# A decoder kernel whose sorted stages get most of their norm, turn and logits' input made in the last ticks of attention, with two quads of heads in shared result rows

## The chip, the cores and the metric

The kernel runs on one core of a Trainium2 chip. The metric is the device time of one execution in microseconds; less is better. The time of the kernel before is 877.23 us, the median of three runs (874.15 to 877.95).

The engines are called as the profile calls them: PE (TensorE's matmuls and transposes) with PEld (its weight loads), DVE (VectorE), ACT (ScalarE), POOL (GpSimd) and SP (SyncE, which issues DMAs). PEq and SPq are the engines' own sequencers.

## The reference

A decoder of two layers on x of 8 x 256 x 128 (2048 tokens of 128 numbers) with a context of the same shape. Every stage reads a norm of x and adds its result to x:

```python
x = x + _L0_attn_ref(_layernorm(x), ...)          # self-attention, 16 heads of 8, one key/value head
x = x + _L0_xattn_ref(_layernorm(x), ctx_1024, ...)   # attention over the context, with biases
x = x + _L0_ffn_ref(_layernorm(x), ...)           # 8 experts, two per token
x = x + _L1_attn_ref(_layernorm(x), ...)          # attention across the batch, and a dynamic conv
x = x + _L1_xattn_ref(_layernorm(x), ctx_1024, ...)   # attention over the context, relative bias
x = x + _L1_ffn_ref(_layernorm(x), ...)           # 8 experts, one per token
```

The two expert stages are what the change is about. In the first, `router_logits = x @ router_w.T`, the two best experts of each token are mixed by a softmax of their logits, and an expert is `gelu(x @ w1.T + b1) @ w2.T + b2`. In the second:

```python
skip = x
xn = _rms_norm(x, scale)                              # x is already a layer norm
ids = jnp.argmin(_dist2(xn, centroids), axis=-1)      # |xn|^2 + |c|^2 - 2 xn.c
a, g = jnp.split(xn @ up_w[e], 2, axis=-1)
out = (a * silu(g)) @ down_w[e]                       # for e = ids
return out + skip
```

## The kernel before

All of x stays on chip in `x_all`: 16 tiles of 128 tokens, two tiles for each of the 8 batches (the code calls a batch of 256 tokens a unit where the norm of the next stage is made). The stages follow one another behind a barrier: `self_cross` (self-attention of 8 batches and then cross attention of 8, so n = 16), the expert stage `ffn0`, `across`, `relative` (n = 8), and `ffn1`.

**Attention** (`attention_phase`, L172 to L719) takes its order from one list, `attention_steps(n)` (L130 to L169). Every engine walks the list and issues those steps that are its own, in that order, so a step that waits holds all later steps of its engine. One tick t is 16 heads. For each head the list has the scores of a head six places back (`SCORES_LAG`), the row maximum (`max`: matmul at L647, VectorE's reduction at L560), and the entries of the table `TICK` (L94 to L120): (head, step, distance to t, number). So in one tick VectorE reduces the maxima of batch t, ScalarE takes the exponentials of the scores (L505), TensorE multiplies the weights with V (`pv`, L683, four quads of four heads), and batches t+1 to t+3 are normed, turned and projected. `negm` and `read_negm` turn the maxima into mask rows, which SP writes by two DMAs into rows 96 and 97 of `stackQ` (L376); the scores of the batch need them (`s_mrows`).

The finish of a batch: two quads write their results into `outP`, each head in 32 rows, eight result numbers and one row sum; ScalarE copies the 128x512 block to `oT` (`ot`); TensorE transposes it (`fin`, L702); VectorE takes the reciprocal of the row sums and multiplies (`read_fin`, L575 and L579); then `ont`, `out` and the sum into x (`read_out`). `ot`, `fin` and `read_fin` happen twice per batch, for quads 0 and 1 and for quads 2 and 3. `qk` of a later batch waits for the first `read_fin` of an earlier one, since both use `miscB`. The last two ticks, t = n and t = n+1, have no maxima and no next batch: the drain.

**The start** of attention has warm matmuls (`WARM_FIRST`, `WARM_SECOND`, `WARM_THIRD`) on TensorE, the preparation of batches 0 and 1, then tick 0. In `self_cross` GpSimd clears V and fills the rows of ones once (`fill_ones`).

**The expert stages** (`sorted_ffn_phase`, L839 to L1555, called with `gated` False and True) begin with the front: VectorE's statistics in chunks of four tiles (`norm_stats`, L762, L765), GpSimd's inverse roots (six small steps, L75 to L80), VectorE's norm (L1242), in `ffn1` also the rms norm (L1252), TensorE's turn, ScalarE's copy, the logits' matmuls (L1436, for which the profile counts 32, two per tile), 40 idle transposes (`keep_warm`, L1443), and the picks of VectorE (L1312), which TensorE counts (L1449). In `ffn1` the distances need the squares that ScalarE takes (L1182). From the counts come the places of the tokens by expert; the token rows are then gathered by DMA (L1151), 36 more idle transposes bridge that, the experts' matmuls run (first step per tile: turn L1485 and ScalarE's `x_high` L1206), results are scattered (L1156) and gathered again. In `ffn1` GpSimd adds x and its norm (the skip) in four wide instructions (L1140).

**Across** (`across_phase`, L1558) has small rows for the relative bias, `relrow` and `pos`, of its own; its first ScalarE step is at L1798. `build_decoder` (L2138) strings the stages together.

## Time and profile before

| | before |
|---|---|
| median of three runs | 877.23 us |
| the profiled execution | 875.7 us |
| its span | 874.0 us |
| PE busy | 689.3 us (79%) |
| DVE busy | 572.5 us (66%) |
| ACT busy | 411.5 us (47%) |
| POOL busy | 421.2 us (48%) |

The span is the time from the first to the last instruction that the profile has; the execution's own time is 1.7 us more. By the timeline, `self_cross` fills the span to 297.9, `ffn0` follows, the first instruction of `across` comes at 470, `relative` takes 588.9 to 751.9, and `ffn1` the rest.

An engine's busy share is a mean over all stages. A stage of attention and the front of an expert stage have different limits, so the views below are read by stretch. A row of a timeline gives start, duration, engine and line, what is written from what, and in brackets how long the engine was idle before and what ended that. PEclk is the share of TensorE's full clock that was granted.

### The profile page before, as it was taken

The page shows a single profiled execution, that of the slowest core. Times are in us where ns is not written, and L with a number is a line of the kernel's source. Part 1 is how long each engine was busy: PE and PEld are TensorE (multiplying, and loading weights), DVE is VectorE, ACT ScalarE, POOL GpSimd, SP SyncE. Part 2 cuts the span into 40 slices and gives each one's busy share as a digit, 9 for nine tenths or more (in the row PEclk, how much of TensorE's full clock was granted, in tenths as well). Part 3 has the DMA queues.
Part 4 walks back from the last instruction along what each step waited for, and adds up shares of the span by engine and source line. Part 5 has one row for each costly group of instructions (what it writes and reads, how often), then busy time and mean ns, then how long its engine had stood idle before and what let it go on. Part 6 is the DMA issues. An engine that isn't in the chain of part 4 may idle for free. (4 is left out here: it accounts for less than half of the span.)

```text
span 874.0 us, 16329 instructions
## 1 busy us (share of the span) xinstructions
PE 689.3 (79%) x5559; PEld 494.0 (57%) x5572; DVE 572.5 (66%) x1288; ACT 411.5 (47%) x858; POOL 421.2 (48%) x504
## 2 busy tenths in 40 slices
PE   5899999999999466999941855766899999258871
PEld 4366666666665266788831435764466665147751
DVE  4677888778786347455546879965777884444643
ACT  5367677677777301655520530001367767121530
POOL 6434255355340144777744369704443530443774
PEclk9589999999999857999985989888699999758996
DMA  6343234554540010111141100005655530010114
GB/s 184 109 117 102 77 112 104 110 130 104 111 100 2 14 37 6 55 53 53 53 117 33 18 1 1 1 0 139 151 123 123 137 73 2 16 36 13 52 53 120
DMA packets 73149, 62.07 MB, mean 71 GB/s; under 512 B 10058, under 2 KB 65034, under 8 KB 72906
## 3 DMA queue, kind: packets, MB, share of 16 engines
q1 hardware_dynamic: 69102, 52.90, 24.6%
q0 software_dynamic: 3968, 8.13, 3.1%
q8 instruction: 48, 0.79, 0.4%
q14 instruction: 31, 0.25, 0.1%
HBM read 34.39 MB, written 26.18 MB: 69 GB/s over the span
## 5 line engine op out<-in xcount | busy, mean ns | idle before, releaser
L560 DVE TENSOR_REDUCE self_cross_mx<-self_cross_maxP 128x2 f32<-128x512 f32 x256 | 164.8, 684 | 51.9 <-PE self_cross_maxP L647 51.0
L505 ACT ACTIVATE self_cross_prob<-self_cross_scoresP 128x512 f32<-128x512 f32 x256 | 139.2, 604 | 27.5 <-PE self_cross_scoresP L669 26.4
L647 PE MATMUL self_cross_maxP<-stackK,stackQ 96*128 96x256 bf16 x512 | 103.9, 288 | 3.3 <-DVE self_cross_mx L560 2.1
L669 PE MATMUL self_cross_scoresP<-stackQ,stackK 98*128 98x256 bf16 x512 | 98.6, 277 | 4.5 <-DMA stackQ<-self_cross_mparts 4.4
L560 DVE TENSOR_REDUCE relative_mx<-relative_maxP 128x2 f32<-128x512 f32 x128 | 82.7, 685 | 27.5 <-PE relative_maxP L647 26.8
L505 ACT ACTIVATE relative_prob<-relative_scoresP 128x512 f32<-128x512 f32 x128 | 69.7, 601 | 15.4 <-PE relative_scoresP L669 14.8
L386 POOL TENSOR_TENSOR self_cross_parts<-self_cross_qk,self_cross_parts 128x512 bf16<-128x512 f32 x15 | 17.4, 1157 | 116.3 <-ACT self_cross_parts L475 60.1
L1156 POOL DMA_INDIRECT result_rows<-ffn_y,ffn_put x62 | 61.0, 984 | 21.9 <-issue 15.9
L683 PE MATMUL self_cross_outP<-self_cross_prob,Vp 128*32 128x256 f32 x1024 | 68.5, 385 | 1.5 <-ACT self_cross_prob L505 1.2
L1391 DVE TENSOR_TENSOR ffn_hlo<-ffn_hTP,ffn_hhi 128x512 fp32r<-128x512 f32 (+1 forms) x62 | 36.5, 589 | 46.8 <-ACT ffn_hhi L1223 46.8
L669 PEld LDWEIGHTS self_cross_scoresP<-stackQ,stackK 98*128 98x128 bf16 x512 | 44.7, 99 | 37.1 <-ACT self_cross_prob L505 14.2
L647 PEld LDWEIGHTS self_cross_maxP<-stackK,stackQ 96*128 96x128 bf16 x512 | 45.0, 101 | 29.4 <-DVE self_cross_mx L560 22.7
L647 PE MATMUL relative_maxP<-stackK,stackQ 96*128 96x256 bf16 x256 | 53.0, 294 | 3.2 <-DVE relative_mx L560 2.2
L1523 PE MATMUL ffn_yP<-experts_down,ffn_hhi 128*128 x202 | 55.0, 344 | 0.7 <-DVE ffn_hlo L1391 0.6
L669 PE MATMUL relative_scoresP<-stackQ,stackK 98*128 98x256 bf16 x256 | 48.3, 276 | 2.8 <-DMA stackQ<-relative_mparts 2.8
L1524 PE MATMUL ffn_yP<-experts_down,ffn_hlo 128*128 x202 | 44.9, 222 | 0.0
L1151 POOL DMA_INDIRECT ffn_xn<-token_rows,ffn_take x39 | 37.8, 970 | 14.4 <-issue 10.7
L683 PEld LDWEIGHTS self_cross_outP<-self_cross_prob,Vp 128*32 128x32 f32 x1024 | 26.7, 109 | 26.6 <-issue 9.7
L1093 POOL MEMSET ffn_power<- 128x16 f32 x2 | 0.2, 114 | 80.8 <-POOLq L57 80.8
L1523 PEld LDWEIGHTS ffn_yP<-experts_down,ffn_hhi 128*128 128x128 f32 x202 | 38.0, 188 | 1.3 <-issue 1.3
L1524 PEld LDWEIGHTS ffn_yP<-experts_down,ffn_hlo 128*128 128x128 f32 x202 | 38.7, 191 | 0.0
L1206 ACT ACTIVATE ffn_xhi<-ffn_xTP 128x128 fp32r<-128x128 f32 x62 | 17.2, 277 | 42.0 <-PE ffn_xTP L1485 41.5
(353 smaller groups left out, 1665.1 us busy)
## 6 DMA issues: line engine op xcount, KB each, us to landing
stackQ<-part_scratch SPq DMA_DIRECT2D x48, 192.0 KB, 3.4
part_scratch<-self_cross_parts SPq DMA_DIRECT2D x32, 192.0 KB, 2.4
stackK<-part_scratch SPq DMA_DIRECT2D x32, 192.0 KB, 4.7
part_scratch<-self_cross_parts SPq DMA_DIRECT2D x32, 128.0 KB, 2.1
self_cross_raw<-experts SPq DMA_DIRECT2D x8, 512.0 KB, 3.7
ffn_late<-result_rows SPq DMA_DIRECT2D x12, 256.0 KB, 4.5
part_scratch<-relative_parts SPq DMA_DIRECT2D x16, 192.0 KB, 2.7
relative_raw<-experts SPq DMA_DIRECT2D x8, 384.0 KB, 3.2
```

Source lines behind the costliest of these rows:

```text
L386: eng.tensor_tensor(parts[:, 1, :, :], qk32[:, :, :], parts[:, 0, :, :], ALU.subtract).then_inc(s_part, 1)
L505: act.activation(prob[q % 2][:, m % QUAD, :, :].rearrange("p b c -> p (b c)"), scoresP[m % SBANKS][:, :, :].rearrange("p b c -> p (b c)"), ...
L560: dve.tensor_reduce(mx[v % 2][:, :, k:k + 1], maxP[m % 2][:, :, :], AX.X, ALU.max).then_inc(s_max, 1)
L647: ins = pe.matmul(maxP[m % 2][:, c, :], stackQ[v % STACKS][0:ROWS_MAX, k, c * P:(c + 1) * P], stackK[v % STACKS][0:ROWS_MAX, head_of(v, k) ...
L669: ins = pe.matmul(scoresP[m % SBANKS][:, c, :], stackK[v % STACKS][:, head_of(v, k), c * P:(c + 1) * P], stackQ[v % STACKS][:, k, :], star ...
L683: ins = pe.matmul(outP[32 * g:32 * g + 32, k % 2, :], Vp[v % VBUFS][:, c, at:at + 32], prob[k % 2][:, g, c, :], start=(c == 0), stop=(c == ...
L1151: pool.indirect_dma_start(xg[i % GATHERS], None, xtab, bass.IndirectOffsetOnAxis(ap=take[:, i:i + 1], axis=0)).then_inc(s_gather[i % GATHE ...
L1156: pool.indirect_dma_start(ytab, bass.IndirectOffsetOnAxis(ap=put[:, i:i + 1], axis=0), y[i % YBUFS][:, :], None)\
L1206: act.activation(xhi[i % 2][:, :], xTP[i % 2][:, 0:P], ACT.Copy).then_inc(s_xhi, 1)
L1391: dve.tensor_tensor(hlo[i % 2][:, :], hTP[i % 2][:, 0:n_down * P], hhi[i % 2][:, :].bitcast(F32), ALU.subtract)\
L1523: pe.matmul(dst[:, 0:2 * P], hhi[i % 2][:, cols], both, start=(k == 0), stop=False, skip_group_check=True)
L1524: ins = pe.matmul(dst[:, 0:P], hlo[i % 2][:, cols], hi, start=False, stop=(gated and k == n_down - 1), skip_group_check=True)
```

## The change

**Result rows.** Each head's piece of V is now 32 columns: 16 empty, the 8 numbers and the one, and 7 empty. Read from one of two offsets (`SLOT`), it puts the head in the upper or the lower half of its 32 result rows; the second quad adds to the rows of the first, so all four quads fill one `outP`. `ot`, `fin` and `read_fin` happen once per batch. The heads are taken in the order of `turn_of`. `qk` now waits for `s_x`, the finished sum of the batch five before.

**Start.** V's clear and the rows of ones are shared between GpSimd and VectorE; the preparation of batch 1 moves into the first heads of tick 0 (`FIRST_TICK`); `WARM_THIRD` is 64.

**Drain.** A new object `Front` holds what the next expert stage needs. `DRAIN` is a table for the last two ticks, (tick, head, step, units): statistics, roots, norm, in `relative` the rms norm, turn and copy of units 0 to 5. The norm and its turned form lie in two `stackQ` buffers that are free by then. `fload` issues the load of the router's weights at the start of attention.

**Expert stage.** It begins with the logits' matmuls of units 0 to 5 (24 as the profile counts), two tiles each unit, makes units 6 and 7, and has fewer idle transposes. In `ffn1` the skip becomes one ScalarE instruction per tile, x (1 + r) - m r with two per-token operands, after the lanes.

**Across.** `relrow` and `pos` lie in `stackK`; ScalarE clears the two used `stackQ` buffers first, and SP waits for that (`s_cleared`).

The core of the diff:

```diff
-VW = HD + 1
-VCOLS = H * VW + 32
+PAIRS = NQUAD // 2
+SLOT = 16
+VW = 2 * SLOT
+VCOLS = SLOT + H * VW
...
-    (1, "fin", -2, 0),
...
-    (5, "read_fin", -2, 0),
...
-    (7, "ot", -2, 1),
+    (7, "ot", -2, 0),
...
-    (10, "fin", -2, 1),
-    (10, "read_fin", -2, 1),
+    (10, "fin", -2, 0),
...
-    (15, "ot", -1, 0),
...
-WARM_THIRD = 30
+WARM_THIRD = 64
+
+FIRST_TICK = (
+    (0, "norm"),
+    (0, "xnt"),
+    (0, "read_xnt"),
+    (1, "qk"),
+    (1, "read_qk"),
+    (2, "v"),
+    (2, "read_v"),
+    (2, "clear"),
+)
+
+
+DRAIN = (
+    (0, 1, ("fstat", range(0, 6))),
+    (0, 1, ("froot", range(0, 1))),
+    (0, 11, ("fnorm", range(0, 6))),
+    (1, 0, ("fstat", range(6, 7))),
+    (1, 0, ("froot", range(1, 2))),
+    (1, 0, ("fscale", range(0, 6))),
+    (1, 1, ("fturn", range(0, 2))),
+    (1, 1, ("fcopy", range(0, 2))),
+    (1, 3, ("fturn", range(2, 4))),
+    (1, 3, ("fcopy", range(2, 4))),
+    (1, 5, ("fturn", range(4, 6))),
+    (1, 5, ("fcopy", range(4, 6))),
+)
...
+    for kind in ("load", "weights_in", "fload"):
         add(kind, 0)
-    for kind in ("norm", "xnt", "read_xnt", "qk", "read_qk", "v", "read_v", "clear"):
-        add(kind, 1)
...
+            if t == 0:
+                for at, kind in FIRST_TICK:
+                    if at == h:
+                        add(kind, 1)
...
+        def turn_of(k):
+
+            return 8 * (k // 8) + 2 * (k % QUAD) + k // QUAD % 2
...
+                elif kind == "weights":
...
-                            pool.memset(t[:, :, :], 1.0).then_inc(s_vones, 1)
-                        pool.wait_ge(s_vones, VBUFS)
+                        for i in range(2):
+                            fill_v(pool, s_vones, i, i)
...
-                        act.wait_ge(s_vones, VBUFS)
+                    if v < VBUFS and first_load:
+                        act.wait_ge(s_vones if v < 2 else s_vones2, 2 * (v % 2) + 2)
...
+                if kind == "fstat":
+                    dve.wait_ge(s_x, n - B + v + 1)
+                    front_stats(dve, front, x_all, v)
+                elif kind == "fnorm":
+                    dve.wait_ge(s_scores, H * (n - 2))
+                    front_norm(dve, front, x_all, v)
+                elif kind == "fscale" and front.gated:
+                    front_scale(dve, front, v)
+                elif kind == "fcopy":
+                    dve.wait_ge(front.s_turn, v + 1)
+                    dve.wait_ge(s_scores, H * (n - 1))
...
+                    if first_load:
+                        for i in range(2, VBUFS):
+                            fill_v(dve, s_vones2, i, i - 2)
+                        fill_ones(dve, s_kones2, 2, 0)
...
+                elif kind == "fturn":
+                    if v >= 2:
+                        pe.wait_ge(front.s_xnT, v - 1)
+                    else:
+                        pe.wait_ge(s_max, H * n)
+                    front_turn(pe, front, v, maxP[v % 2][:, 0, :], ident)
...
-                    if v >= 4:
-                        pe.wait_ge(s_on, 2 * (v - 4) + 1)
+                    if v >= 5:
+                        pe.wait_ge(s_x, v - 4)
...
-                                        stackK[v % STACKS][:, head_of(v, k), c * P:(c + 1) * P],
-                                        stackQ[v % STACKS][:, k, :], start=True, stop=True)
+                                        stackK[v % STACKS][:, head_of(v, turn_of(k)), c * P:(c + 1) * P],
+                                        stackQ[v % STACKS][0:ROWS_ALL, turn_of(k), :], start=True, stop=True)
...
+                    if k == 0 and v >= 1:
+                        pe.wait_ge(s_oT, v)
+                    second = k % 2 == 1
                     for c in range(HALVES):
                         for g in range(QUAD):
-                            at = VW * head_of(v, QUAD * k + g)
-                            ins = pe.matmul(outP[32 * g:32 * g + 32, k % 2, :], Vp[v % VBUFS][:, c, at:at + 32],
-                                            prob[k % 2][:, g, c, :], start=(c == 0), stop=(c == HALVES - 1),
-                                            skip_group_check=True)
+                            at = VW * head_of(v, turn_of(QUAD * k + g)) + (0 if second else SLOT)
+                            ins = pe.matmul(outP[32 * g:32 * g + 32, k // 2, :], Vp[v % VBUFS][:, c, at:at + VW],
+                                            prob[k % 2][:, g, c, :], start=(not second and c == 0),
+                                            stop=(second and c == HALVES - 1), skip_group_check=True)
                     ins.then_inc(s_pv, 1)
...
-                    pe.wait_ge(s_oT, 2 * v + k + 1)
-                    if k == 0:
-
-                        if v >= 1:
-                            pe.wait_ge(s_x, v)
-                        else:
-                            pe.wait_ge(s_v, min(v + 4, n))
-                    else:
-
-                        pe.wait_ge(s_xnT, min(v + 5, n))
-                        pe.wait_ge(s_mlo, min(v + 2, n))
+                    pe.wait_ge(s_oT, v + 1)
+
+                    pe.wait_ge(s_xnT, min(v + 5, n))
...
+                    if v >= 1 and v + 4 >= n:
+                        pe.wait_ge(s_x, v)
...
+EARLY_UNITS = B - 2
+ROOTS = ((0, EARLY_UNITS), (EARLY_UNITS, 1), (EARLY_UNITS + 1, 1))
...
+def front_stats(dve, f, x_all, u):
+    for i in range(HALVES * u, HALVES * u + HALVES):
+        dve.bn_stats(f.bn[:, i, :], x_all[:, i, :]).then_inc(f.s_bn, 1)
+    dve.wait_ge(f.s_bn, HALVES * (u + 1))
...
+def front_root(pool, f, g):
+
+    first, count = ROOTS[g]
...
+    per = 2 if f.gated else 1
+    pool.wait_ge(f.s_stat, first + count)
...
+        pool.tensor_tensor(ms, f.mv[:, tiles, 1], f.rstd[:, tiles], ALU.mult).then_inc(f.s_ms, 1)
+        pool.wait_ge(f.s_ms, 2 * g + 1)
+        pool.tensor_tensor(ms, ms, f.rstd[:, tiles], ALU.mult).then_inc(f.s_ms, 1)
...
+    return 0 if u < EARLY_UNITS else u - EARLY_UNITS + 1
...
+    dve.wait_ge(f.s_stat, u + 1)
+    for i in range(HALVES * u, HALVES * u + HALVES):
+        ins = dve.tensor_scalar(f.xn[:, i, :], x_all[:, i, :], f.mv[:, i, 0:1], f.rstd[:, i:i + 1], ALU.subtract, ALU.mult)
+    ins.then_inc(f.s_xh if f.gated else f.s_norm, 1)
+
...
+    dve.wait_ge(f.s_newton, NEWTON_STEPS * 2 * (root_of(u) + 1))
+    dve.wait_ge(f.s_xh, u + 1)
+    for i in range(HALVES * u, HALVES * u + HALVES):
+        ins = dve.scalar_tensor_tensor(out=f.xn[:, i, :], in0=f.xn[:, i, :], scalar=f.rms[:, i:i + 1],
+                                       in1=f.scale_b[:, :], op0=ALU.mult, op1=ALU.mult)
+    ins.then_inc(f.s_norm, 1)
...
+                pool.tensor_scalar(stay[:, :], n.rstd[:, :], 1.0, None, ALU.add).then_inc(s_stay, 1)
+                pool.tensor_tensor(shift[:, :], n.mv[:, :, 0], n.rstd[:, :], ALU.mult).then_inc(s_stay, 1)
+                pool.wait_ge(s_stay, 2)
+                pool.tensor_scalar(shift[:, :], shift[:, :], -1.0, None, ALU.mult).then_inc(s_stay, 1)
             pool.memset(ones16[:, :], 1.0).then_inc(s_masks, 1)
...
-            if gated:
-                for c in range(CHUNKS):
-                    xt = x_all[:, CT * c:CT * c + CT, :]
-                    pool.wait_ge(s_xh, c + 1)
-                    pool.tensor_tensor(xt, xt, xn[:, CT * c:CT * c + CT, :], ALU.add).then_inc(s_skip, 1)
...
+            def copy_turn(u):
+                act.wait_ge(n.s_turn, u + 1)
+                act.activation(n.xnT[:, u * S:(u + 1) * S], hP[u % 2][:, 0:S], ACT.Copy).then_inc(n.s_xnT, 1)
+
             if gated:
-                squares(range(CHUNKS))
+                for u in range(EARLY_UNITS):
+                    squares(u)
+            for u in range(EARLY_UNITS, B):
+                copy_turn(u)
+            if gated:
+                for u in range(EARLY_UNITS, B):
+                    squares(u)
             else:
...
+            if gated:
+                act.wait_ge(s_stay, 3)
+                act.wait_ge(n.s_norm, B)
+                for c in range(CHUNKS):
+                    for i in range(CT * c, CT * c + CT):
+                        ins = act.activation(x_all[:, i, :], x_all[:, i, :], ACT.Identity, bias=shift[:, i:i + 1],
+                                             scale=stay[:, i:i + 1])
+                    ins.then_inc(s_skip, 1)
...
-            rest = range(1, CHUNKS)
-            norm_stats(dve, n, x_all, 0)
-            norm_stats(dve, n, x_all, 1)
-            norm([0], 0)
-            for c in range(2, CHUNKS):
-                norm_stats(dve, n, x_all, c)
+            last = B - 1
+            front_stats(dve, n, x_all, last)
+            front_norm(dve, n, x_all, last - 1)
             if gated:
-                rms_norm([0], 1)
+                front_scale(dve, n, last - 1)
             dve.tensor_reduce(every8[:, :], ident[:, :].rearrange("p (g e) -> p e g", e=E), AX.X, ALU.add).then_inc(s_every, 1)
+            front_norm(dve, n, x_all, last)
             if gated:
-                for c in rest:
-                    norm([c], 2)
-                    rms_norm([c], 3)
-            else:
-                norm(rest, 1)
+                front_scale(dve, n, last)
...
+            pe.wait_ge(n.s_in, n.n_in)
+            for u in range(EARLY_UNITS):
+                logits(u)
             if gated:
...
+            else:
+                pe.wait_ge(s_bias_in, 16)
+                pe.transpose(biasP[0:E * BK, 0:P], braw[:, :, :].rearrange("p e c -> p (e c)"), ident[:, :]).then_inc(s_bias_mm, 1)
+            for u in range(EARLY_UNITS, B):
+                front_turn(pe, n, u, hP[u % 2][:, 0:S], ident)
+                ins = logits(u)
             ins.then_inc(s_logit, 1)
...
-            keep_warm(40)
+            keep_warm(16 if gated else 30)
             pe.wait_ge(s_masks, 11 + 2 * HALF_G)
             pe.wait_ge(s_picks, 1)
...
-            keep_warm(36)
+            keep_warm(26 if gated else 36)
...
-        relrow = sb("relrow", [H, 5, S], BF16)
-        pos = sb("pos", [H, S], F32)
+        relrow = stackK[0][0:H, 0:5, :]
+        pos = stackK[1][0:H, 0:2, :].rearrange("p h q -> p (h q)").bitcast(F32)
...
+            sp.wait_ge(s_cleared, 2)
...
+            for t in dirty:
+                act.activation(t[0:ROW_M, :, :].rearrange("p h q -> p (h q)").bitcast(F32),
+                               ident[0:ROW_M, 0:1].to_broadcast([ROW_M, H * S // 2]), ACT.Copy, scale=0.0).then_inc(s_cleared, 1)
```

`front_stats`, `front_norm`, `front_scale` and `front_turn` do for one unit (two tiles) what the kernel before does for a chunk of four tiles: two `bn_stats` and two `bn_aggr`, two `tensor_scalar`, two `scalar_tensor_tensor`, two transposes.

## Rows read from the trace of the kernel before

**Rows 1.** windows: length, PE, PEld, DVE, ACT, POOL busy, clock, DMA share, GB/s

```profile
134.94:150.69 15.75, 15.56 (x157) 10.29 (x155) 13.07 (x31) 11.85 (x26) 8.08 (x13) 1.00 0.58 134
...
166.44:184.80 18.36, 16.76 (x157) 11.24 (x155) 13.25 (x30) 12.04 (x26) 8.07 (x13) 0.91 0.48 117
...
286.00:297.90 11.90, 7.00 (x74) 3.63 (x66) 1.86 (x6) 5.29 (x11) 0.01 (x1) 1.00 0.00 0
...
297.90:323.00 25.10, 11.11 (x49) 9.71 (x50) 12.31 (x49) 2.39 (x4) 11.54 (x30) 0.50 0.18 44
...
751.90:785.70 33.80, 11.52 (x51) 10.32 (x52) 17.77 (x65) 7.26 (x37) 19.48 (x48) 0.50 0.12 34
```

**Rows 2.** chain that ended last: start, us, engine, what

```profile
778.88 6.83 PE ffn_yP L1436 x32
```

**Rows 3.** timeline, ffn0: start, us, engine line, out<-in [idle before <-releaser]

```profile
327.91 0.29 DVE L1312 CAST ffn_picks<-ffn_picks 128x256 bf16<-128x256 f32 x1
...
330.18 0.28 PE L1449 MATMUL ffn_hTP<-ffn_ones,ffn_picks 128*128 128x128 bf16 x2
```

**Rows 4.** timeline, ffn1's front and its first expert tile

```profile
751.86 0.87 DVE L762 BATCH_NORM_STATS2 ffn_bn<-x_all 128x6 f32<-128x128 f32 x4 [1.05 <-PEq L57]
...
755.69 1.11 DVE L1242 TENSOR_SCALAR ffn_xn<-x_all,ffn_mv,ffn_rstd 128x128 f32<-128x128 f32 x4 [1.38 <-POOL ffn_rstd L80]
...
779.18 0.30 ACT L1182 ACTIVATE ffn_sq<-ffn_xs 128x128 f32<-128x128 f32 x1
...
788.48 0.23 DVE L1312 CAST ffn_picks<-ffn_picks 128x128 bf16<-128x128 f32 x1
...
791.80 0.22 PE L1449 MATMUL ffn_hTP<-ffn_ones,ffn_picks 128*128 128x128 bf16 x1
...
805.35 0.28 ACT L1206 ACTIVATE ffn_xhi<-ffn_xTP 128x128 fp32r<-128x128 f32 x1 [5.78 <-PE ffn_xTP L1485]
```

**Rows 5.** timeline, GpSimd's roots of 2 and of 12 tiles, first and last instruction

```profile
148.03 0.19 POOL L75 TENSOR_SCALAR self_cross_nt<-self_cross_mv 128x2 f32<-128x2 f32 x1
...
149.91 0.20 POOL L80 TENSOR_TENSOR self_cross_rstd<-self_cross_rstd,self_cross_nt 128x2 f32<-128x2 f32 x1
...
759.34 0.40 POOL L75 TENSOR_SCALAR ffn_nt<-ffn_mv 128x12 f32<-128x12 f32 x1 [0.53 <-DVE ffn_mv L765]
...
767.40 0.21 POOL L80 TENSOR_TENSOR ffn_rms<-ffn_rms,ffn_nt 128x12 f32<-128x12 f32 x1
```

**Rows 6.** timeline of one tick; last line: L376's landing times

```profile
135.82 1.15 SPq L376 DMA_DIRECT2D stackQ<-self_cross_mparts  x2
...
139.06 0.38 PE L669 MATMUL self_cross_scoresP<-stackQ,stackK 98*128 98x256 bf16 x2
...
139.29 0.25 DVE L575 RECIPROCAL self_cross_rec<-self_cross_miscB 128x16 f32<-128x16 f32 x1
...
139.57 0.29 DVE L579 TENSOR_TENSOR self_cross_on<-self_cross_miscB,self_cross_rec 128x128 f32<-128x128 f32 x1
...
143.66 0.47 PEld L702 LDWEIGHTS self_cross_miscA<-ident,self_cross_oT 128*128 128x128 f32 x4
...
DMA to landing us min/median/max: 1.8/1.8/3.7
```

**Rows 7.** timeline, last tick of relative, TensorE

```profile
740.78 0.61 PE L669 MATMUL relative_scoresP<-stackQ,stackK 98*128 98x256 bf16 x4
...
745.60 1.07 PE L683 MATMUL relative_outP<-relative_prob,Vp 128*32 128x256 f32 x16 [1.23 <-ACT relative_prob L505]
```

**Rows 8.** timeline, TensorE in the tick that a late DMA lengthened

```profile
171.65 0.61 PE L669 MATMUL self_cross_scoresP<-stackQ,stackK 98*128 98x256 bf16 x2 [1.60 <-DMA stackQ<-self_cross_mparts]
```

**Rows 9.** timeline, start of self_cross

```profile
18.18 0.42 SPq L346 DMA_DIRECT2D stackK<-part_scratch  x1
...
25.49 0.69 DVE L560 TENSOR_REDUCE self_cross_mx<-self_cross_maxP 128x2 f32<-128x512 f32 x1 [5.97 <-PE self_cross_maxP L647]
```

**Rows 10.** timeline, ScalarE's first instruction of across

```profile
476.30 0.60 ACT L1798 ACTIVATE across_xnT<-across_turnP 128x512 f32<-128x512 f32 x1 [31.03 <-PE across_turnP L2037]
```

261 lines of the change are left out of this document (146 added, 115 removed).

## The prediction

> **What bounds the kernel now.** I read the chain of waits first, to see which stages hold the end back, then the table of stretches to see how full each engine is there, then the timelines of those stretches. Three kinds of stage matter here.
>
> The two routing fronts (from the start of a sorted stage to the first matmul of its count) are serial chains on an almost empty chip. In ffn1 the front's first 33.8 us have TensorE busy for 11.5 and VectorE for 17.8, at a granted clock of 0.50, which is the 1.2 GHz level [rows 1]. The chain goes statistics, roots, norm, turn, 32 logits' matmuls in 6.83 us [rows 2], and then 40 idle transposes of 6.1 us, from 785.7, where the logits end, to the count, which stands behind them in TensorE's order [rows 2, 4]. The picks were ready at 788.7, and the count began at 791.8, as the transposes ended [rows 4], so 3 us of them are on the path. In ffn0 the picks were ready at 328.2 and the count began at 330.18 [rows 3], for the same reason.
>
> The attention ticks (one batch, 15.75 us) have TensorE busy 15.56 us at full clock [rows 1]. VectorE is full in the first half of a tick, TensorE in the second.
>
> The drains of attention (the last two ticks) have VectorE almost idle, because no row maxima are left to take. That idle time is where the change puts the norm.
>
> All times below are for the profiled execution: 875.7 us, of which 874.0 are its span. The median of the three runs is 877.2, so 1.5 us is added at the end.
>
> **ffn0's front.** Before, the count's first matmul starts 330.18 - 297.9 = 32.3 us after the stage starts [rows 1, 3]. After, only units 6 and 7 of eight are left. VectorE: statistics of unit 7, half of the 0.87 us row for four tiles plus half its aggregates and two hand-overs, 0.95. GpSimd: root of two tiles, 148.03 to 150.11, 2.1 us [rows 5], so 3.1. VectorE: norm of unit 7, two tiles at 1.11/4 = 0.28 [rows 4], 3.7. TensorE meanwhile: 24 logits' matmuls that wait for nothing. They cost 0.21 each at 1.2 GHz [rows 2], 5.1 us, or 2.6 at 2.4 GHz. In the trace the clock stayed at full through the last 11.9 us of the drain and was 0.50 in the front [rows 1], where TensorE had nothing to do for its first 3 us. Now it has 24 matmuls at once, so I take 2.4 GHz. Behind them the bias transpose (its input lands about 3 us in) and, twice, a turn of two transposes (0.24, half of the four in [rows 6]), a copy of about 0.4 (0.28 for 128 columns, [rows 4]) and four logits (0.44), with hand-overs of 0.1: 6.1 us. The route after it is unchanged, 4.85 us from the last logit, picks at 11.1. The warm transposes are now 30, from 6.1 to 9.6 at the full clock, and no longer last. Count at 11.4. Gain 32.3 - 11.4 = **20.9**. At 1.2 GHz the same chain gives logits at 9.3 and warm transposes until 14.7, a gain of 17.5.
>
> **ffn1's front.** Before: 791.8 - 751.86 = 39.9 us [rows 4]. After: GpSimd makes two roots for the last unit, 2 x 2.1 plus two products of 0.3, done at 5.8; VectorE's scale 6.4; turn and copy 7.2; logits 7.8. ScalarE has 12 squares first (0.30 each, [rows 4]: 3.6 us, hidden), but the last four come behind the last copy, so the distances wait until 8.5. Route from there 3.0 us (785.7 to 788.7, [rows 2, 4]) plus 0.3 of hand-over: count at 11.8, with 16 warm transposes (1.8 us) well clear. Gain **28.1**; at 1.2 GHz 27.2.
>
> The sum x + norm moves from GpSimd, four wide instructions, to ScalarE, 16 instructions between the last lanes and the first x_high. ScalarE was idle for 5.78 us just there [rows 4]. At the 0.30 of a square 16 cost 4.8 and nothing is late. If the cover were gone, each 0.1 us more per instruction would put 0.6 us on the path. The Trainium skill ("ScalarE: Activation LUTs", What ACT_TABLE_LOAD costs) says that every pointer operand adds about 93 ns; with two of them its formula makes 16 instructions cost about 6.2 us, and by it the first x_high would come 0.4 us late. No row before has two pointers. The sum goes by the row.
>
> **Attention ticks.** Gone per batch: one ScalarE copy of 128x512, four transposes (0.47 us of loads, [rows 6]), one reciprocal and one product (0.54 us from 139.29 to 139.83, [rows 6]). These stood in the VectorE-bound first half, and the qk matmuls, which waited for that product, now wait for something long done. Added: the remaining pair is twice as wide, about 0.16 us in the second half, where VectorE has gaps. Net between 0.3 and 0.55; I take 0.4. The PV matmuls keep number and size: the second quad accumulates where the first did, as the second half of keys already does. A new order of heads and 32 columns per head in V cost nothing on TensorE, whose loads were 32 columns before. 14 ticks of self_cross and 6 of relative are full: 20 x 0.4 = **8.0**. In the first drain tick the scores wait for the mask rows' DMA anyway, so nothing comes there.
>
> **Starts.** The preparation of batch 1 moves behind the first maxima and 34 more warm transposes fill the wait. One of batch 0's loads is issued at 18.18, and the first maximum is reduced at 25.49 after 5.97 us idle [rows 9]. With 1.8 us, the shortest landing in these rows [rows 6], and 1 us for the matmuls and the second load, the first could be 4.5 us earlier. Against that, norm, turn, qk and v of batch 1 then interrupt the maxima on both engines, batch 1's load is issued later and ScalarE's clearing falls on read_xnt of batch 2. I take 0 for self_cross and 1 for relative, which has no bias and no clearing: **1.0**, bounds -3 and +5. The wider V clears (three times the columns, half of them now on VectorE) lie in idle time: 5.97 us of it [rows 9].
>
> **Drains, the price.** After the negative maxima, 0.9 us into the tick (134.94 to 135.82, [rows 1, 6]), VectorE makes statistics of six units (about 4.5 us), GpSimd the roots, VectorE 12 norms at 0.28 (3.4 us). In self_cross the root takes half of the 8.3 us below, so the norms run about 9.5 to 13 us into a tick of some 11 and push read_out and fstat 6 behind them. The copies of turns 0 and 1 come behind those, and turns 2 and 3 wait for these copies in TensorE's order ahead of scores 14 and 15: **+0.8** before the last PV. In relative both roots of 12 tiles take 8.3 us (759.34 to 767.61, [rows 5]) and six fscales (3.5 us) come between fstat 6 and the copies. Turns 0 and 1 stand on TensorE right behind the scores of 740.78 [rows 7], but their scale is done only some 3.5 us later. Queued behind them are scores 12 to 15 and PV quads 2 and 3. The copies hold turns 2 to 5 a little more. The last PV, at 745.60 [rows 7], comes **+4.2** later; bounds 2.5 and 6. The wider read_fin at the end of each phase: **+0.3** together.
>
> **Across** clears two stacks on ScalarE first. ScalarE's first instruction there came at 476.30 after 31 us idle, 6.3 of them in this phase [rows 10]: hidden, 0. Two of them would have to pass 6 us to show. DMA: the router loads go ahead of the stage, the same in number.
>
> **Sum:** -20.9 - 28.1 - 8.0 - 1.0 + 0.8 + 4.2 + 0.3 = -52.7. 875.7 - 52.7 = 823.0, and with the 1.5 us to the median 824.5.
>
> **Rivals.**
> *A, the mask rows take the place of the removed work.* In a tick their DMA is issued from 135.82 to 136.97, lands 1.8 us after the second issue of about 136.4, so at 138.2, and the scores that need it start at 139.06 [rows 6]. Slack 0.8, and the tick's first half shrinks by 0.5. For it: landings up to 3.7 us [rows 6]. Against it: 0.3 us remain in the median. If it absorbs the 8 us: 832.5.
> *B, half clock in the fronts.* 3.4 + 0.9 us: 829.
> *C, more is saved.* The ticks give 0.55, the start its better bound, relative's drain only 2.5: 3 + 3.5 + 1.7 less: 816.
> *D, slower.* If the shorter first half makes TensorE wait for the mask rows in every tick and its clock falls there, each tick costs what the one late landing cost: a wait of 1.60 us and a mean clock of 0.91 in a tick of 18.36 us for 15.75, 2.6 us [rows 1, 8]. It decides from 52.7 us, 20 such ticks of 2.6, and there are 20 full ones; then the time is 877. One more in a drain makes it slower, about 880. The Trainium skill ("TensorE: Matmul & The Clock Gate", HAM oscillation) warns of just this pattern, a DMA wait in every round that drops the clock every round; the trace shows it once.
> *E, it doesn't do what it says:* six units' norms done but late, so that the next stage waits for the copies. The stage starts behind a barrier, so they would only lengthen the drain; at most the 7.4 us of logits and warm transposes stay: inside B.
>
> **Chances.** The forecast with its own bounds (818 to 829) 0.70, A 0.10, B 0.08, C 0.09, D 0.02, no change 0.01. The range reaches from C's end to A's: 815 to 833. This kernel's runs can tell about 0.5%, 4.4 us, from no change. Faster 0.97, same 0.01, slower 0.02.
>
> **What would show it.** Count's first matmul about 11.3 us (ffn0) and 11.8 us (ffn1) after the stage starts, granted clock near 1 there; ticks of 15.3 us with TensorE still over 98% busy; in relative's drain TensorE idle some 3.5 us ahead of the turns, released by VectorE's scale; ScalarE's 16 sums over before the first x_high. Wrong would be: a wait for stackQ's mask rows in each tick, a clock of 0.5 in the fronts, or a front whose last wait is one I haven't named (masks of GpSimd, token rows' DMA).

## The result, and the profile after

The changed kernel takes 837.51 us (median of 4 runs, 836.17 to 838.07); the kernel before took 875.93 beside it (4 runs). The ratio is 0.956, with a 95% interval of 0.953 to 0.959. The forecast was 824.5 with a range of 815 to 833: the sign is right, the size is not, and the time lies outside the range. By spans, 874.0 became 836.0: 38.0 us gained where the sum had 52.7.

The page of the changed kernel, its first lines:

```profile
span 836.0 us, 16127 instructions
## 1 busy us (share of the span) xinstructions
PE 692.5 (83%) x5500; PEld 487.1 (58%) x5500; DVE 566.2 (68%) x1257; ACT 406.9 (49%) x848; POOL 419.5 (50%) x522
```

TensorE has 59 instructions fewer, although 68 warm matmuls were added, and is busy 3 us longer than before. Its windows (columns as in [rows 1]): a steady cross tick, a steady tick of relative, the front of ffn0, the front of ffn1.

```profile
202.22:217.75 15.53, 15.41 (x153) 9.65 (x150) 12.78 (x29) 11.43 (x25) 8.07 (x13) 1.00 0.59 137
...
625.59:640.80 15.21, 15.21 (x153) 9.75 (x150) 12.27 (x24) 11.10 (x23) 7.00 (x7) 1.00 0.58 133
...
298.80:313.50 14.70, 13.54 (x62) 12.77 (x63) 6.51 (x25) 0.98 (x3) 7.62 (x23) 0.50 0.28 73
740.70:753.60 12.90, 11.72 (x53) 10.95 (x54) 5.79 (x23) 5.65 (x35) 7.04 (x32) 0.50 0.29 83
```

Both fronts run at 0.50 again, as in [rows 1], though TensorE is now busy for nine tenths of them. The steady ticks are 0.2 us (cross) and 0.5 us (relative) shorter.

The stretches, from the same marks in both timelines (a phase's first negative maxima, its last ones, the last sum into x, the first statistics of a stage, the count's first matmul), against the terms of the sum:

| stretch | before | after | change | forecast |
|---|---|---|---|---|
| self_cross: start to the first negative maxima | 40.40 | 43.86 | +3.5 | 0 |
| relative: the same, from its first statistics | 33.08 | 35.63 | +2.6 | -1.0 |
| ticks of self_cross, first to last negative maxima | 235.41 | 232.86 | -2.6 | -5.6 |
| ticks of relative | 106.95 | 104.71 | -2.2 | -2.4 |
| drain of self_cross, to the last sum | 21.02 | 21.03 | 0.0 | +0.95 |
| drain of relative | 21.79 | 25.08 | +3.3 | +4.35 |
| ffn0: start to count | 32.26 | 15.68 | -16.6 | -20.9 |
| ffn1: start to count | 39.94 | 13.16 | -26.8 | -28.1 |
| the rest (both stages behind their count, across) | | | +0.8 | 0 |

14.7 us are missing: 7.0 at the starts, 5.6 in the fronts, 3.2 in the ticks, 0.8 in the rest; the drains give 2.0 back.

**The start.** VectorE and TensorE in tick 0 of self_cross (start, duration, what, and in brackets the idle time before and its releaser):

```profile
22.26 0.69 DVE L624 TENSOR_REDUCE self_cross_mx<-self_cross_maxP 128x2 f32<-128x512 f32 x1 [4.52 <-PE self_cross_maxP L716]
...
25.85 0.69 DVE L624 TENSOR_REDUCE self_cross_mx<-self_cross_maxP 128x2 f32<-128x512 f32 x1 [1.21 <-PE self_cross_maxP L716]
...
28.40 0.69 DVE L624 TENSOR_REDUCE self_cross_mx<-self_cross_maxP 128x2 f32<-128x512 f32 x1 [1.34 <-PE self_cross_maxP L716]
...
43.86 0.40 DVE L629 TENSOR_SCALAR self_cross_mparts<-self_cross_miscA 16x256 bf16<-16x256 f32 x1
...
24.70 0.69 PE L681 MATMUL self_cross_miscA<-ident,self_cross_xn 128*128 128x128 f32 x2 [0.39 <-DVE self_cross_bo L609]
25.18 0.63 PE L716 MATMUL self_cross_maxP<-stackK,stackQ 96*128 96x256 bf16 x2
25.86 1.22 PE L697 MATMUL self_cross_miscB<-self_cross_xnT,self_cross_wq 128*128 128x256 f32 x2
26.88 1.06 PE L698 MATMUL self_cross_miscB<-self_cross_xnT,self_cross_wk 128*128 128x256 f32 x2
```

The first maximum comes 3.2 us earlier than in [rows 9], within what I had reckoned possible. But then the next three maxima come one at a time, 3.6, 2.6 and 2.2 us apart, between the steps of batch 1's preparation, at half clock (a pair of projections takes 1.06 us, in a steady tick 0.59). From the first maximum to the negative maxima it takes 21.6 us for 14.9 before. Before, the same steps lay in the 6 us in which the load was awaited.

**The front of ffn0**: the 24 early logits' matmuls, the last logits read, the 30 idle transposes, the picks, the count.

```profile
299.02 5.26 PE L1562 MATMUL ffn_yP<-ffn_front_rT,stackQ 128*128 128x8 f32 x24 [1.72 <-PEq L59]
...
308.55 0.29 DVE L1441 COPY ffn_lg<-ffn_yP 128x128 f32<-128x128 f32 x1 [6.05 <-PE ffn_yP L1562]
...
308.30 6.38 PE L1584 MATMUL ffn_yP<-ident 128*128 128x128 f32 x30
...
313.07 0.29 DVE L1448 CAST ffn_picks<-ffn_picks 128x256 bf16<-128x256 f32 x1
...
314.51 0.27 PE L1590 MATMUL ffn_hTP<-ffn_ones,ffn_picks 128*128 128x128 bf16 x2
```

24 matmuls take 5.26 us where I had 2.6, and they stand ahead of the turns of the last two units. Logits are complete 9.7 us after the stage's start (298.83), where the sum said 6.1 at full and 9.3 at half clock. Then the idle transposes last 6.4 us, where the half-clock sum had 5.4 (9.3 to 14.7), and count waits for them, 1.15 us beyond the picks (313.36).

This mark differs from run to run though the code of the front is the same. In runs 1, 2 and 5 below, which don't touch ffn0's front, count came at +14.73, +15.25 and +14.71 us after the stage's start for +15.68 here. What differs is when the clock came back within the idle transposes: 13.5, 14.6 and 13.5 us after the start there, 15.4 here.

**The drain of relative**: VectorE's scales, and TensorE's turns behind the scores of 726.10, with the last PV.

```profile
726.10 0.61 PE L738 MATMUL relative_scoresP<-stackQ,stackK 98*128 98x256 bf16 x4
728.67 0.93 PE L1005 MATMUL relative_maxP<-ident,stackQ 128*128 128x128 f32 x4 [1.96 <-DVE stackQ L997]
...
733.78 1.07 PE L753 MATMUL relative_outP<-relative_prob,Vp 128*32 128x256 f32 x16 [0.44 <-ACT relative_prob L553]
...
727.91 3.31 DVE L997 SCALAR_TENSOR_TENSOR stackQ<-stackQ,ffn_front_rms,ffn_front_scale_b 128x128 f32<-128x128 f32 x12 [0.19 <-issue]
```

The mechanism is the one forecast: TensorE idle, released by VectorE's scale (2.0 us, forecast 3.5). The last PV comes 19.1 us after the last negative maxima, 16.6 before [rows 7]: +2.6, the lower end of my bounds. The finish behind it took 0.7 us longer than before: VectorE's wider read_fin, and from 737.5 on half clock under the last matmuls.

**The tick.** TensorE's waits for mask rows in all of the changed kernel (us in total, times, longest):

```profile
PE self_cross_scoresP L738 <- DMA stackQ<-self_cross_mparts: 4.7, 4, 1.9
...
PE relative_scoresP L738 <- DMA stackQ<-relative_mparts: 2.5, 2, 1.3
```

The kernel before had 4.4 (5 times) and 2.8 (twice). So neither rival A nor D took place: the late landings are as rare and as long as before.

### The profile page after: what moved, and what is told of

It reads as the page before. It is cut to its first block and busy times, and to the rows that moved or that the text cites. A ratio compares the mean times of both kernels' runs of the same rounds, so it can differ in the third digit from the quotient of the medians.

```text
span 836.0 us, 16127 instructions
## 1 busy us (share of the span) xinstructions
PE 692.5 (83%) x5500; PEld 487.1 (58%) x5500; DVE 566.2 (68%) x1257; ACT 406.9 (49%) x848; POOL 419.5 (50%) x522
## 5 line engine op out<-in xcount | busy, mean ns | idle before, releaser
L436 POOL TENSOR_TENSOR self_cross_parts<-self_cross_qk,self_cross_parts 128x512 bf16<-128x512 f32 x15 | 17.3, 1154 | 118.8 <-ACT self_cross_parts L523 56.6
L1296 POOL DMA_INDIRECT stackQ<-token_rows,ffn_take x62 | 60.0, 968 | 23.5 <-issue 17.1
L738 PEld LDWEIGHTS self_cross_scoresP<-stackQ,stackK 98*128 98x128 bf16 x512 | 44.4, 99 | 37.5 <-ACT self_cross_prob L553 13.5
L716 PEld LDWEIGHTS self_cross_maxP<-stackK,stackQ 96*128 96x128 bf16 x512 | 42.8, 101 | 38.9 <-DVE self_cross_mx L624 28.8
L1910 POOL TENSOR_TENSOR across_cproduct<-across_vS,across_taps 128x1024 f32<-128x1024 f32 x16 | 33.8, 2133 | 4.6 <-PE across_convP L2254 4.5
L1378 ACT ACTIVATE ffn_h<-ffn_hP 128x512 f32<-128x512 f32 x39 | 23.3, 598 | 24.9 <-PE ffn_hP L1642 24.9
```

The source lines that it names most:

```text
L716: ins = pe.matmul(maxP[m % 2][:, c, :], stackQ[v % STACKS][0:ROWS_MAX, k, c * P:(c + 1) * P], stackK[v % STACKS][0:ROWS_MAX, head_of(v, k) ...
L738: ins = pe.matmul(scoresP[m % SBANKS][:, c, :], stackK[v % STACKS][:, head_of(v, turn_of(k)), c * P:(c + 1) * P], stackQ[v % STACKS][0:ROW ...
L1296: pool.indirect_dma_start(xg[i % GATHERS], None, xtab, bass.IndirectOffsetOnAxis(ap=take[:, i:i + 1], axis=0)).then_inc(s_gather[i % GATHE ...
L1378: act.activation(h32[i % 2][:, :], hP[i % 2][:, :], ACT.Gelu).then_inc(s_h, 1)
L1910: pool.tensor_tensor(cproduct[m % 2][:, :, :].rearrange("p s (h d) -> p s h d", d=HD), vS[:, :, half, :].rearrange("p s (h d) -> p s h d", ...
```

## The experiments

All are the changed kernel with the edit shown, except the sixth. Ratios are to the kernel before, run on the same chip.

**1. Batch 1 prepared ahead of tick 0.**

```diff
-WARM_THIRD = 64
+WARM_THIRD = 30
...
-            if t == 0:
-                for at, kind in FIRST_TICK:
-                    if at == h:
-                        add(kind, 1)
...
+    for kind in ("norm", "xnt", "read_xnt", "qk", "read_qk", "v", "read_v", "clear"):
+        add(kind, 1)
```

> The changed kernel with one part undone: the preparation of batch 1 stands ahead of tick 0 again and the third warm-up has 30 matmuls, as in the kernel before. Everything else is the changed kernel. Theory (the start is where the forecast went wrong: the preparation inside tick 0 runs as a serial chain in TensorE's order at half clock and holds the maxima): the first negative maxima come 3.5 us earlier in self_cross (40.4 instead of 43.9) and 2.5 us earlier in relative, and the whole is 5 to 6 us faster than the changed kernel, about 831.5. Rival (the later start comes from the wider clears of V and the clearing by ScalarE, or from the router's load queued on SP): both marks stay within 1 us and the time stays at 836 to 838.

828.11 us, ratio 0.946 (0.941 to 0.950). VectorE at the start of self_cross:

```profile
25.44 1.29 DVE L617 TENSOR_REDUCE self_cross_mx<-self_cross_maxP 128x2 f32<-128x512 f32 x2 [5.97 <-PE self_cross_maxP L709]
...
27.78 4.06 DVE L617 TENSOR_REDUCE self_cross_mx<-self_cross_maxP 128x2 f32<-128x512 f32 x6
...
39.44 0.41 DVE L622 TENSOR_SCALAR self_cross_mparts<-self_cross_miscA 16x256 bf16<-16x256 f32 x1
```

The first maximum is 3.2 us later than in the changed kernel and the negative maxima 4.4 us earlier; in relative they come 2.9 us earlier (32.69 after its start). The wider clears are all still there, so the rival is out. The time fell by 9.4, more than these 7.4: the ticks of self_cross, 228.55 us in all, took 4.3 less with fewer late mask rows (1.8 us of waits), those of relative 2.9 more (5.0 us of waits), and ffn0's count came 1.0 us earlier, as said above.

**2. The same with the 64 warm matmuls kept** (`WARM_THIRD = 64`).

> As the first run, but with the 64 warm matmuls of the changed kernel, so TensorE has no gap before the preparation of batch 1. If the granted clock is what makes the preparation long, it stays at full here until the load is awaited, the preparation is over about 2 us sooner than in the first run, and the maxima start when the second load lands, near 22.3 instead of 25: another 2 to 3 us in self_cross and as much in relative, in all 8 to 11 us under the changed kernel (827 to 830). If the chain over VectorE, ScalarE and GpSimd is what makes it long, it equals the first run within 1 us.

829.74 us, ratio 0.948 (0.944 to 0.952): as the first. The negative maxima come at 38.65 (0.8 earlier) and 33.06 (0.4 later). The total can't tell the two apart, so longer warming is worth nothing measurable. This run also settles whether the order or the clock shortens the start. In self_cross the clock was 0.50 from the first maximum to the negative maxima here, as in the changed kernel, and they still come 5.2 us earlier. In relative the clock was back for some 3 us of the start in this run and in the first, but it was so too in runs 3 and 7, which keep the new order and took 36.05 and 35.76 us. The old order took 34.79 in the one run (9) where the clock stayed at 0.50. So the order is what counts.

**3. Warm matmuls in TensorE's waits of the last tick.**

```diff
+LAST_WARM = {9: 6, 12: 8, 14: 4, 15: 5}
...
+            if t == n + 1 and h in LAST_WARM:
+                add("warm", 0, LAST_WARM[h])
```

> The changed kernel with 23 warm matmuls more per attention phase, put into TensorE's waits of the last tick: 6 ahead of fin, 8 ahead of ont, 4 ahead of out, 5 behind out. Nothing else changes. Theory (both fronts lose their time to the half clock, which fell while TensorE was nearly idle in the finish of the last batch): the granted clock stays at 1.0 into the fronts, the count's first matmul comes 11 us after the stage's start in ffn0 instead of 15.7, and 11.5 instead of 13.2 in ffn1; the whole is 5 to 7 us faster than the changed kernel, about 831. Rival (the pause at the barrier alone drops the clock, or what the front gains is given back in the waits behind it): granted clock 0.5 in both fronts, or the first gather no earlier, and 836 to 839.

833.74 us, ratio 0.951 (0.948 to 0.954): 3.8 us less than the changed kernel, where 5 to 7 were expected. Count came at +13.24 in ffn0, half of the gain expected over +15.68, and at +12.56 in ffn1, a third of it. Windows of the finish, of the first 1.9 us of ffn0's logits, and behind them:

```profile
292.00:297.00 5.00, 3.94 (x30) 2.70 (x28) 1.21 (x3) 0.60 (x2) 0.00 (x0) 1.00 0.00 0
297.20:299.10 1.90, 1.89 (x16) 1.90 (x16) 1.37 (x7) 0.00 (x0) 1.02 (x3) 0.91 0.51 73
299.20:301.00 1.80, 1.80 (x10) 1.80 (x11) 0.69 (x2) 0.00 (x0) 1.53 (x11) 0.50 1.01 297
```

The clock now holds over the barrier (TensorE idle for 1.2 us there) and falls within a row of logits' matmuls that has no gap, 1.7 us after the stage's start; in ffn1 it fell after 0.8 us. In the changed kernel it had fallen ahead of the barrier, in the thin finish of the last batch. In runs 1 and 5, with the same thin finish, it fell only at the barrier, and ffn0's front ran at 0.50 all the same. Against their counts (+14.7) the gain of this run is 1.5 us.

**4. The turns behind the last PV.**

```diff
-    (1, 1, ("fturn", range(0, 2))),
-    (1, 1, ("fcopy", range(0, 2))),
...
+    (1, 8, ("fturn", range(0, 2))),
+    (1, 8, ("fcopy", range(0, 2))),
+    (1, 11, ("fturn", range(2, 4))),
+    (1, 11, ("fcopy", range(2, 4))),
+    (1, 14, ("fturn", range(4, 6))),
+    (1, 14, ("fcopy", range(4, 6))),
```

> The changed kernel with the turns of units 0 to 5 and their copies moved in the last tick from heads 1, 3 and 5 to heads 8, 11 and 14, behind the last PV. Theory (relative's drain is long because the turns stand on TensorE ahead of scores and PV quads and wait for VectorE's scale): relative's last PV comes 3 to 4 us earlier (at 730 instead of 733.8), the finish behind it is up to 1.5 us longer, so relative's drain is 2 to 3 us shorter; self_cross's stays within 0.5 us. The whole is 2 to 3 us faster, about 835. Rival (VectorE's own work of scales and copies sets the end of the drain, wherever TensorE's turns stand): no gain, 837 to 839.

830.68 us, ratio 0.949 (0.945 to 0.952). Relative's drain takes 21.29 us (25.08), even a little less than in the kernel before (21.79), with the whole norm inside it. Scale and last PV there:

```profile
725.01 3.25 DVE L997 SCALAR_TENSOR_TENSOR stackQ<-stackQ,ffn_front_rms,ffn_front_scale_b 128x128 f32<-128x128 f32 x12
...
727.72 1.07 PE L753 MATMUL relative_outP<-relative_prob,Vp 128*32 128x256 f32 x16 [1.23 <-ACT relative_prob L553]
```

The scales run beside the scores and PVs now, and the last PV waits for ScalarE's exponentials, as in [rows 7]. VectorE's work did not set the end. Of the 6.8 us, 3.8 are this drain; the ticks of self_cross happened to be 2.3 shorter, and the counts of the two fronts came 0.8 and 0.3 earlier.

**5. Statistics at head 13 instead of 10.**

```diff
-    (10, "stat", 3, 0),
...
+    (13, "stat", 3, 0),
```

> The changed kernel with one entry of the tick table moved: the statistics of the next batches go from head 10, right behind the wider read_fin, to head 13. They exist only in the 8 cross ticks. Theory (a cross tick saves only 0.22 us, where the others save 0.5, because VectorE does read_fin and statistics, 1.5 us, in one piece and the maxima behind them hold TensorE's matmuls): the steady cross tick goes from 15.53 to 15.2 to 15.3 us, 2 to 2.5 us in all. Rival (the cross tick is bound elsewhere, by TensorE's own work): 15.5 still, and a time within 1 us of the changed kernel.

835.4 us, ratio 0.954 (0.951 to 0.958): the total can't tell it from the changed kernel (two of its ticks in self_cross took 18.7 and 18.1 us behind late mask rows, which weighs more), but the steady cross tick, between two starts of the negative maxima, is 15.21 us for 15.53:

```profile
203.41 0.40 DVE L629 TENSOR_SCALAR self_cross_mparts<-self_cross_miscA 16x256 bf16<-16x256 f32 x1
...
218.62 0.40 DVE L629 TENSOR_SCALAR self_cross_mparts<-self_cross_miscA 16x256 bf16<-16x256 f32 x1
```

In the changed kernel VectorE has one piece of 1.5 us at head 10, and five maxima queue behind it:

```profile
211.40 0.35 DVE L638 RECIPROCAL self_cross_rec<-self_cross_miscA 128x32 f32<-128x32 f32 x1
...
211.79 0.42 DVE L642 TENSOR_TENSOR self_cross_on<-self_cross_miscA,self_cross_rec 128x256 f32<-128x256 f32 x1
...
212.13 0.48 DVE L591 BATCH_NORM_STATS2 self_cross_bn<-x_all 128x6 f32<-128x128 f32 x2
212.64 0.25 DVE L594 BATCH_NORM_AGGREGATE self_cross_mv<-self_cross_bn 128x2 f32<-128x6 f32 x2
212.80 3.10 DVE L624 TENSOR_REDUCE self_cross_mx<-self_cross_maxP 128x2 f32<-128x512 f32 x5
```

**6. The shared result rows alone**, on the kernel before: the tick table's `ot`, `fin`, `read_fin`, `turn_of`, V's layout and clears, `qk`'s wait. To have room, `xn` and `xnT` of the expert stages lie in two `stackQ` buffers, and across clears them.

> The kernel before with the shared result rows alone: ot, fin and read_fin once per batch, the new order of heads, the wider V with its clears shared, qk's wait on the finished sum, and, to have room, xn and its turned form in two stackQ buffers with across's clearing. Both fronts, the drains, the start and the warm-up counts are those of the kernel before. If the tick's saving stands by itself: steady ticks 15.14 in self-attention, 15.53 in cross, 15.22 in relative (15.63, 15.75, 15.72 before), and a total 5 to 8 us under the kernel before, about 870. The forecast took 8. If the mask rows' DMA takes the saving (rival A of the prediction), the waits of scores for stackQ's mask rows are 4 us or more longer than the 4.4 us of the kernel before, and the total is within 2 us of it.

868.99 us, ratio 0.993 (0.990 to 0.996), 5.5 us less than the kernel before beside it; the forecast for the ticks was 8.0. Steady cross ticks are 15.52, self-attention 15.13, relative 15.22. Its ticks of self_cross take 228.79 us in all, 6.6 less than before and 4.1 less than in the changed kernel. Not all of that is the change: before, TensorE waited 4.4 us for mask rows in self_cross, and here less:

```profile
PE self_cross_scoresP L681 <- DMA stackQ<-self_cross_mparts: 1.6, 2, 1.1
```

By the ticks without a late landing (0.50 less in self-attention, 0.22 in cross, 0.34 in the last two) the saving there is some 4.5 us, an estimate. The ticks of relative, with one last tick of 15.85 us, took 106.54 in all, only 0.4 less than before. Rival A is out here as well. Across took 118.90 us with the same clearing of two buffers, 118.99 before: it is hidden. The twelve profiles of this study had 118.8 to 120.8, so the 0.7 of the table is scatter.

**7. The third, and two warm matmuls of 256 columns behind the logits of each early unit.**

```diff
             def logits(u):
...
+                if u < EARLY_UNITS:
+                    for i in range(2):
+                        pe.matmul(xTP[1 if gated else 0][:, 0:2 * P], ident[:, :].bitcast(BF16)[:, 0:P],
+                                  ident[:, :].bitcast(BF16), start=True, stop=True)
```

> The third run (23 warm matmuls in the waits of the last tick) and two warm matmuls of 256 columns behind the logits of each of units 0 to 5. In the third run the clock held until the expert stage and fell 2 us into the 24 logits' matmuls, though these run without a gap. Theory (those matmuls of 8 columns don't keep the clock up): here the granted clock stays near 1.0 through the front, count's first matmul at 11 to 11.5 us in ffn0 (13.2 in the third run) and near 11.5 in ffn1 (12.6), 2 to 3 us faster than the third run in all. Rival (the pause at the barrier is what drops it, with a delay): the clock falls all the same, and the added matmuls make the front up to 1.5 us longer.

835.0 us, ratio 0.954 (0.952 to 0.957). In ffn0 the clock fell all the same and the added matmuls made the front longer (count +15.74); in ffn1 it held until 2.8 us after the stage's start, 0.8 us in the third run, and count came at +12.23. Windows of both fronts, in ffn0 behind the fall and in ffn1 ahead of it:

```profile
298.80:312.00 13.20, 12.26 (x60) 11.14 (x61) 4.91 (x18) 0.98 (x3) 6.85 (x21) 0.50 0.29 81
740.00:742.30 2.30, 2.30 (x26) 2.25 (x26) 1.85 (x9) 2.30 (x17) 1.40 (x5) 1.00 0.75 210
```

**8. Together**: the edits of 1, 4, 5 and 7 (with 3 in it).

> The changed kernel with batch 1 prepared ahead of tick 0 and 30 warm matmuls (7.3 us by the marks of the first run), the turns late in the last tick (3.8 by the fourth), the statistics at head 13 (2 expected) and the warm matmuls of the seventh run (5 expected). If the parts are independent, 18 us under the changed kernel, about 819; if the causes overlap or the clock's part doesn't come, 822 to 826.

818.61 us, ratio 0.937 (0.934 to 0.941): 18.9 us less than the changed kernel, where the sum had 18. That they agree to 1 us is partly chance, as the four executions lie between 815.15 and 821.46. Here ffn0's front ran at full clock from end to end, while in ffn1 it fell 3.6 us after the stage's start, as the early logits ended, and count came at +11.90:

```profile
288.50:300.60 12.10, 8.87 (x79) 8.10 (x79) 6.94 (x25) 0.98 (x3) 7.62 (x23) 1.00 0.34 88
...
723.00:731.20 8.20, 7.08 (x32) 6.05 (x30) 3.23 (x12) 1.98 (x11) 4.62 (x22) 0.50 0.13 36
```

ffn0's count came at +12.13: the forecast's 11.4 for a full clock was 0.7 too little, with 12 warm matmuls in it that the forecast didn't have. The start is the first run's (39.51), relative's drain 21.91, the ticks of self_cross 226.23.

**9. The eighth without the matmuls between the logits.**

> The eighth run without the 12 warm matmuls between the logits; the 23 in the waits of the last tick stay. In the eighth run the clock stayed full through ffn0's front, in the seventh it fell there, with the same matmuls between the logits. If they matter together with the fuller last tick, the clock falls within ffn0's logits here as in the third run and the front's count comes at 13.2 us instead of 12.1, 1 to 3 us slower in all than the eighth. If the late turns of the last tick alone carry it (more TensorE work just ahead of the barrier), count stays near 12 and the time near 818.

819.62 us, ratio 0.935 (0.931 to 0.938): the total can't be told from the eighth's. The clock fell at 290 us, within ffn0's logits, and count came at +13.68, 1.55 us later than in the eighth; across happened to take 120.8. So the late turns alone don't carry the clock through in ffn0. In ffn1, though, it held through all 24 early logits' matmuls, with nothing between them, and fell 3.9 us after the stage's start (726.50); count came at +11.91, as in the eighth:

```profile
726.64 2.82 PE L1559 MATMUL ffn_yP<-ffn_front_rT,stackQ 128*128 128x8 f32 x24 [1.18 <-PEq L59]
...
727.00:728.50 1.50, 1.50 (x16) 1.50 (x15) 1.35 (x7) 1.50 (x11) 0.99 (x3) 1.00 0.76 212
```

So the matmuls between the logits gained nothing in ffn1. That they are what held the clock in the eighth's ffn0 is not shown either: one trace has it with them and one without.

**10. 16 idle transposes for 30 ahead of ffn0's count** (`keep_warm(16)`).

> The changed kernel with 16 idle transposes instead of 30 ahead of ffn0's count. In the changed kernel they run at half clock, end 1.1 us after the picks are ready, and count waits for them. If that is all they do, count's first matmul comes at 14.5 to 14.6 us instead of 15.7 and the time falls by about 1 us. If they also bring the clock back for what follows, the first gather comes no earlier than now (31.9 us after the stage's start), since the steps behind run slower, and nothing is gained.

837.72 us, ratio 0.957 (0.954 to 0.961). Picks, count and first gather:

```profile
311.67 0.29 DVE L1448 CAST ffn_picks<-ffn_picks 128x256 bf16<-128x256 f32 x1
...
312.11 0.37 PE L1590 MATMUL ffn_hTP<-ffn_ones,ffn_picks 128*128 128x128 bf16 x2 [1.56 <-DVE ffn_picks L1448]
...
328.62 1.22 POOL L1296 DMA_INDIRECT stackQ<-token_rows,ffn_take  x1 [2.80 <-DVE ffn_take L1492]
```

Count came at +14.65, 1.0 us earlier than in the changed kernel, and the time did not change. But runs 1 and 5, with all 30 transposes, had their count at +14.73 and +14.71, so the 1.0 us can't be put down to the 14 transposes left out. From count to the first gather it took 16.51 us for 16.18 to 16.19 in the changed kernel and those two: TensorE was idle for 1.56 us ahead of the count and its clock was still 0.50 behind it. The first gather came 31.2 us after the stage's start, for 30.9 to 31.9 in the changed kernel and runs 1, 2 and 5. So this run doesn't show that fewer transposes gain anything, nor that the 30 cost anything.

## Why the prediction was wrong

Two steps carried the time out of the range: the starts, which the sum had at -1.0 and which cost +6.0, and the clock of ffn0's front, taken as 2.4 GHz and measured at half of that, 4.3 us. The ticks' term was too large by 3.2 us and ffn1's by 1.3.

**The front of ffn0: wrong by the clock.** The step that failed is "Now it has 24 matmuls at once, so I take 2.4 GHz". The clock had gone to 0.5 at about 297, in the finish, where TensorE had three short groups in 4 us, and the 24 matmuls did not bring it back. The window of [rows 1] that I leaned on (11.9 us at a mean of 1.00) ended at the barrier in the kernel before, where the clock fell, and says nothing of the stage behind it. Even where the clock held to the barrier with the changed kernel's finish (runs 1 and 5), the front ran at 0.50. Rival B had it: 17.5 at half clock, measured 16.6 here and 17.6 by the counts of runs 1 and 5. The 0.9 between is mostly the idle transposes, 6.4 us where B had 5.4. (A slip beside it: 6.1 and 4.85 add up to 10.95 and not 11.1, so the count at full clock was 11.25 by my own terms.) I gave it 0.08; since half clock was the state of both fronts in the only trace I had, it was the likelier.

**The front of ffn1: the chain was right, its clock wrong, 1.3 us short.** GpSimd's two roots and VectorE's last scale ended 6.4 us after the start, to the tenth as forecast. But the turn of unit 7 then stood behind unit 6's logits at half clock, and the last squares ended at 9.9 instead of 8.5. The skip on ScalarE took 6.25 us for 16 instructions, 0.39 each, where the square's row had made me take 0.30. In the changed kernel it was over at 767.89 and the first x_high, behind idle transposes, started at 768.85, so its sums were over in time. In the fourth run, in which no idle transpose is in the way:

```profile
754.81 6.25 ACT L1359 ACTIVATE x_all<-x_all,ffn_shift,ffn_stay 128x128 f32<-128x128 f32 x16
...
760.39 0.33 PE L1626 MATMUL ffn_xTP<-ident,stackQ 128*128 128x128 f32 x1
760.97 0.25 ACT L1367 ACTIVATE ffn_xhi<-ffn_xTP 128x128 fp32r<-128x128 f32 x1
```

the first x_high starts when the sums end (761.06), 0.58 us after its turn began, for 0.36 in the kernel before (804.99 and 805.35), so about 0.2 late. The Trainium skill ("ScalarE: Activation LUTs", What ACT_TABLE_LOAD costs) made it 6.2 us and 0.4 us late, as an estimate; the trace agrees on the length and shows half of the delay. It did not show in the stage: from count to the last instruction of the four compute engines it took 77.2 us in this run, 77.4 in the changed kernel and 77.7 before.

**The starts: wrong, 7.0 us, the largest miss.** I named the cost ("then interrupt the maxima on both engines") and set it to 0 because the load would land earlier. The first maximum did come 3.2 us earlier in self_cross, but the preparation's steps, a chain over three engines, each in order behind maxima, cost 6.7. The bounds (-3 and +5 for both starts) did not hold +6.0. Runs 1 and 2 show it: 7.4 and 7.8 us come back with the old order.

**The ticks: mechanism right, size off, 3.2 us.** My 0.4 per tick was 0.5 in self-attention and relative, and 0.22 in the cross ticks. I had seen read_fin become wider, but not that it now stood directly ahead of the statistics, which only cross ticks have; run 5 shows that this is the 0.3. The first tick of each phase, partly at half clock (mean 0.76 and 0.74), gained nothing. Most of what else is missing is late mask rows: in self_cross their three ticks took some 5.3 us more than such ticks otherwise do, for 3.5 before. Run 6 has the term by itself: -6.6 in self_cross, of which some 4.5 are ticks without a late landing and the rest fewer late mask rows, and -0.4 in relative, where the forecast had 5.6 and 2.4. So that the total of self_cross came out above 5.6 there is luck.

**The drains: right in kind.** +3.3 in relative for +4.35, 0 in self_cross for +0.95; the scale, its place ahead of the turns, and the queue behind it were as told, though TensorE waited 2.0 us for it instead of 3.5, and run 4 gives 3.8 us back by the order alone.

**Across and the rest: 0, as forecast,** within the scatter of 2 us that across has from run to run.

## What to carry to other kernels

A step moved out of a wait costs what it now interrupts: price it as a chain in the order of the busiest engine, at the clock of that stretch, not by its own instructions. Work that waits for a late producer belongs in an in-order queue behind everything that doesn't; here that order alone was worth 3.8 us. And the clock of a stretch is what the trace shows for that stretch until a run shows another.

## What the runs showed that I had not expected

- In the third run TensorE's clock fell within the 24 logits' matmuls (128x8 results) though they ran without a gap, 1.5 us after their start in ffn0 and 0.7 us in ffn1. In the ninth run's ffn1 it held through all 24. With two warm matmuls between each four it held through them in both fronts of the eighth run and in neither of the seventh. What decides between these stays open.
- With the same finish and the same front, ffn0's clock came back between 13.5 and 15.4 us after the stage's start, which alone moves the count by 1 us. A single trace doesn't settle an edit of that size there.
- Sixteen ScalarE instructions with two per-token operands cost 0.39 us each, the squares 0.29 to 0.30.
- Waits for mask rows vary from 1.6 to 4.7 us in self_cross, over kernels whose ticks are the same. What sets that was not tried; it moves totals by 3 us, so that marks of a stretch tell more than totals where an edit is worth 2 us.
